# Loading the last 64 rows of the down weights once, and writing them to both partition halves during the split

**Trace summary.** How to read it: one execution, slowest core, us unless ns; L and a number is a source line. 1 busy time by engine, 2 the same in 40 slices (tenths; PEclk the granted TensorE clock), 3 DMA queues, 4 the chain that set the end, 5 groups by cost and what they waited for, 6 DMA issues and landing times.

```text
span 941.2 us, 20613 instructions
## 1 busy us (share of the span) xinstructions
PE 797.5 (85%) x4226; PEld 649.8 (69%) x4227; DVE 488.5 (52%) x1258; ACT 441.2 (47%) x982; POOL 391.9 (42%) x316
## 2 busy tenths in 40 slices
PE   7978878978518999998998898999889988899896
PEld 4544544546417788777777787777778777787785
DVE  4576756545414554554445545555455545554452
ACT  2524444541205545555455555555555555555552
POOL 1337666667752333333333333333333333333333
PEclk9979889878659999999999999999999999999999
DMA  8946564445648778878778777788877787687766
GB/s 270 365 164 239 215 223 186 183 175 226 239 172 220 179 167 190 188 171 211 176 172 177 177 179 171 171 193 185 209 175 174 183 209 183 162 185 188 163 125 114
DMA packets 108498, 180.19 MB, mean 191 GB/s; under 512 B 10400, under 2 KB 43936, under 8 KB 108480
## 3 DMA queue, kind: packets, MB, share of 16 engines
q0 software_dynamic: 30976, 73.48, 37.7%
q1 hardware_dynamic: 54448, 64.01, 22.0%
q10 hardware_dynamic: 23056, 42.49, 13.6%
HBM read 92.81 MB, written 87.13 MB: 191 GB/s over the span
## 4 chain that ended last, share of the span: by engine, by line
PE 45%; issue 14%; DVEq 10%; DVE 9%; ACTq 5%; ACT 5%; another core or an unknown queue 4%; POOL 4%; DMA 2%; SPq 1%; POOLq 0%
PE bank L1131 6%; PE bank L1132 6%; PE bank L1135 6%; DVEq L274 4%; PE bank L976 3%; PE bank L1102 3%; POOL x_sorted L376 3%; DVEq L901 3%; PE bank L1120 3%; DVE probT L923 2%; ACTq L274 2%; PE bank L1073 2%; PE bank L1153 2%; PE bank L1151 2%
## 5 line engine op out<-in xcount | busy, mean ns | idle before, releaser
L462 POOL DMA_INDIRECT out_dram<-ctx_all,tile_token x144 | 223.9, 1555 | 437.7 <-ACT ctx_all L615 293.8
L1131 PE MATMUL bank<-w_hi,xT_hi 128*128 x580 | 210.0, 362 | 19.4 <-ACT xT_hi L589 19.4
L1132 PE MATMUL bank<-w_lo,xT_hi 128*128 x580 | 195.9, 338 | 0.0
L376 POOL DMA_INDIRECT x_sorted<-xn_kept,slots x112 | 116.7, 1042 | 51.3 <-issue 33.8
L1135 PE MATMUL bank<-w_hi,xT_lo 128*128 x580 | 124.8, 336 | 0.0
L1131 PEld LDWEIGHTS bank<-w_hi,xT_hi 128*128 128x128 f32 x580 | 109.3, 188 | 21.9 <-issue 19.8
L615 ACT ACTIVATE ctx_all<-bank 128x512 f32<-128x512 f32 x144 | 86.1, 598 | 67.4 <-PE bank L1153 67.2
L607 ACT ACTIVATE probT<-bank 128x192 f32<-128x192 f32 x145 | 47.3, 326 | 138.6 <-PE bank L1135 80.2
L1132 PEld LDWEIGHTS bank<-w_lo,xT_hi 128*128 128x128 f32 x580 | 109.8, 189 | 0.0
L878 DVE TENSOR_TENSOR xT_lo<-bank,xT_hi 128x512 fp32r<-128x512 f32 x146 | 100.5, 688 | 14.5 <-ACT xT_hi L589 14.3
L589 ACT ACTIVATE xT_hi<-bank 128x512 fp32r<-128x512 f32 x146 | 87.0, 596 | 44.1 <-remote 32.1
(11 more groups left out here) (187 smaller groups left out, 1300.7 us busy)
## 6 DMA issues: line engine op xcount, KB each, us to landing
ctx_all<-x_sorted ACTq DMA_DIRECT2D x148, 272.5 KB
w_raw<-in_L_ffn_w_gate_dram SPq DMA_DIRECT2D x32, 384.0 KB
w_raw<-in_L_ffn_w_up_dram SPq DMA_DIRECT2D x32, 384.0 KB
x_sorted<-pad_rows SPq DMA_DIRECT2D x1, 8720.0 KB, 31.2
w_raw<-in_L_ffn_w_down_dram SPq DMA_DIRECT2D x32, 256.0 KB
w_raw<-in_L_ffn_w_down_dram SPq DMA_DIRECT2D x64, 128.0 KB
x_all<-in_x_dram SPq DMA_DIRECT2D x8, 512.0 KB
ctx_all<-in_ctx_dram SPq DMA_DIRECT2D x8, 512.0 KB
```

Of the source, the lines that this page charges most:

```text
L376: pool.indirect_dma_start(out=x_sorted, out_offset=bass.IndirectOffsetOnAxis(ap=to[:, u, k:k + 1], axis=0), in_=rows[:, u, :], in_offset=N ...
L462: pool.indirect_dma_start(out=out, out_offset=bass.IndirectOffsetOnAxis(ap=tile_token[:, i:i + 1], axis=0), in_=y_sb[:, i, :], in_offset=N ...
L1131: pe.matmul(out_gu, xT_hi[:, s, c * P:(c + 1) * P], gate_up(w_hi, c), start=(c == 0), stop=False)
L1132: pe.matmul(out_gu, xT_hi[:, s, c * P:(c + 1) * P], gate_up(w_lo, c), start=False, stop=False)
```

**Old kernel.**

| | us |
|---|---|
| median of 3 runs | 940.29 (936.77 to 940.78) |
| profiled execution, its own time | 942.89 |
| its span in the trace | 941.2 |
| TensorE matmul busy | 797.5 (85%) |
| VectorE busy | 488.5 (52%) |
| ScalarE busy | 441.2 (47%) |
| GpSimd busy | 391.9 (42%) |

**Reference program.**

```python
router_logits = xt @ gate_w.T
routing_weights = jax.nn.softmax(router_logits, axis=-1)
top_w, top_idx = jax.lax.top_k(routing_weights, 8)
...                                   # full_w: the 8 weights of a row, normalised, zero elsewhere
g = jax.nn.silu(jnp.einsum('th,ehi->eti', xt, w_gate))     # w_gate, w_up: 32 x 512 x 192
u = jnp.einsum('th,ehi->eti', xt, w_up)
y = jnp.einsum('eti,eih->eth', g * u, w_down)              # w_down: 32 x 192 x 512
out = jnp.einsum('eth,te->th', y, full_w)
```

**Patch.** The raw down weights are loaded by two transfers for each expert and not by three: the last 64 rows go to partitions 0 to 63 alone. The splits of the down weights are three instructions and not one on each engine: the 512 columns of the first 128 rows, then the 64 last rows to partitions 0 to 63, then the same raw rows to partitions 64 to 127. The counts of the load's semaphore go from 80 to 64 for each expert. The matmuls are the same.

```diff
+        def tail_rows(w, h, at):
+            return w[at:at + I2, bass.ds(h, 1), DA_END:WCOLS].rearrange("p a h -> p (a h)")
...
                 sp.dma_start(w_raw[:, s, GU_END:DA_END], w_down[bass.ds(e, 1), 0:P, :]...).then_inc(S["raw_loaded"], 16)
-                for at in (0, I2):
-                    sp.dma_start(w_raw[at:at + I2, s, DA_END:WCOLS], w_down[bass.ds(e, 1), P:I, :]...).then_inc(S["raw_loaded"], 16)
+                sp.dma_start(w_raw[0:I2, s, DA_END:WCOLS], w_down[bass.ds(e, 1), P:I, :]...).then_inc(S["raw_loaded"], 16)
...
             def split_down_hi(e, h):
-                wait_apart(act_e, "act_passed", (S["raw_loaded"], 80 * (e + 1)))
-                act_e.activation(split_cols(w_hi, h, GU_END, WCOLS), split_cols(w_raw, h, GU_END, WCOLS), ACT.Copy).then_inc(S["down_hi"], 1)
+                wait_apart(act_e, "act_passed", (S["raw_loaded"], 64 * (e + 1)))
+                act_e.activation(split_cols(w_hi, h, GU_END, DA_END), split_cols(w_raw, h, GU_END, DA_END), ACT.Copy)
+                act_e.activation(tail_rows(w_hi, h, 0), tail_rows(w_raw, h, 0), ACT.Copy)
+                act_e.activation(tail_rows(w_hi, h, I2), tail_rows(w_raw, h, 0), ACT.Copy).then_inc(S["down_hi"], 1)
...
             def split_down_lo(e, h):
                 wait_apart(dve, "dve_passed", (S["down_hi"], e + 1))
-                dve.tensor_tensor(split_cols(w_lo, h, GU_END, WCOLS), split_cols(w_raw, h, GU_END, WCOLS),
-                                  split_cols(w_hi, h, GU_END, WCOLS).bitcast(F32), ALU.subtract).then_inc(S["down_ready"], 1)
+                dve.tensor_tensor(split_cols(w_lo, h, GU_END, DA_END), split_cols(w_raw, h, GU_END, DA_END),
+                                  split_cols(w_hi, h, GU_END, DA_END).bitcast(F32), ALU.subtract)
+                dve.tensor_tensor(tail_rows(w_lo, h, 0), tail_rows(w_raw, h, 0), tail_rows(w_hi, h, 0).bitcast(F32), ALU.subtract)
+                dve.tensor_tensor(tail_rows(w_lo, h, I2), tail_rows(w_raw, h, 0), tail_rows(w_hi, h, 0).bitcast(F32), ALU.subtract).then_inc(S["down_ready"], 1)
```

More of the change, by code:

```diff
@@ L292, in load_raw @@
                 sp.dma_start(w_raw[:, s, GU_END:DA_END], w_down[bass.ds(e, 1), 0:P, :].rearrange("a p h -> (a p) h")).then_inc(S["raw_loaded"], 16)
-                for at in (0, I2):
-                    sp.dma_start(w_raw[at:at + I2, s, DA_END:WCOLS], w_down[bass.ds(e, 1), P:I, :].rearrange("a p h -> (a p) h")).then_inc(S["raw_loaded"], 16)
+                sp.dma_start(w_raw[0:I2, s, DA_END:WCOLS], w_down[bass.ds(e, 1), P:I, :].rearrange("a p h -> (a p) h")).then_inc(S["raw_loaded"], 16)
             def store_rows(b):
@@ L306, in _ @@
             load_batch(2)
-            sp.wait_ge(S["raw_loaded"], 80)
+            sp.wait_ge(S["raw_loaded"], 64)
             load_raw(1, 1)
@@ L329, in _ @@
                 sp.wait_ge(S["down_ready"], e - 1)
-                sp.wait_ge(S["raw_loaded"], 80 * e)
+                sp.wait_ge(S["raw_loaded"], 64 * e)
                 sp.wait_ge(S["xT_done"], 2 * e - 1)
@@ L335, in _ @@
                 for s in range(2):
-                    wait_apart(sp, "sp_passed", (S["gate_up_ready"], 2 * pair + s - 1), (S["down_ready"], 2 * pair + s - 1), (S["raw_loaded"], 160 * pair + 80 * s))
+                    wait_apart(sp, "sp_passed", (S["gate_up_ready"], 2 * pair + s - 1), (S["down_ready"], 2 * pair + s - 1), (S["raw_loaded"], 128 * pair + 64 * s))
                     load_raw(2 * pair + s, s)
@@ L407, in split_gate_up @@
             def split_gate_up(e, h):
-                wait_apart(pool, "pool_passed", (S["raw_loaded"], 80 * (e + 1)))
+                wait_apart(pool, "pool_passed", (S["raw_loaded"], 64 * (e + 1)))
                 raw, high, low = (split_cols(w, h, 0, GU_END) for w in (w_raw, w_hi, w_lo))
```

**Estimate beforehand.** The prediction took the expert stage as bound by TensorE, nearly full but stopping when VectorE's activation product comes late. 22 us added by VectorE's splits minus about 11 from the load gave +11 us: 951 us, range 937 to 961.

**Effect.** Slower: a run takes 1.7% more time than it did.

The kernel became slower: 956.16 us (median of 10 runs, 950.18 to 960.05) against 939.57 us (median of 10, 936.77 to 946.49). The ratio is 1.0173, with a 95% interval of 1.0139 to 1.0207: about 16 us.

What follows compares the result with a forecast made beforehand.

Steps and rivals of the forecast that it cites:

- the gain of 11 us: Expert load: one of five transfers goes, landing 0.6 us sooner; 18 waits of ScalarE, 27.7 us, give about 11 us back.
- the added term: VectorE's low down split, ahead of the activation product: +0.85 us per expert, 0.75 exposed, 30 times, so 22 us added.
- slack: Tile at 569.59 us: TensorE takes up VectorE's product without having waited; about 0.1 us of a longer split is absorbed.
- ScalarE's share: ScalarE's high down split: +0.75 us per expert, hidden because the product waits for VectorE's gate/up split after Silu ends.
- the forecast's own slope and fixed time: Cost of a ScalarE split pass: 0.83 ns per column with about 0.2 us fixed.
- The forecast's own example: Load issued at 503.91 us, landing at about 510.2, for which ScalarE's gate/up split was said to have waited.
- The strongest way to the other side: Load lands over 1.2 us earlier, all 27.7 us of waiting go, splits cost some 20: about 932 us; faster by over 0.5%: 0.13.

Runs made afterwards that it cites:

- the two full-height passes: Kernel before, with VectorE's low down split as two 128-partition passes of 512 columns instead of one of 1024: 940.27 us against 941.60 (ratio 0.9998).

**Why the kernel became slower, and where the forecast was right and wrong.**

The forecast was +11 us (951 us, range 937 to 961): 22 us added by VectorE's longer split, nothing by ScalarE's, 11 us won back by the shorter load. It came to +16.6 us (939.57 to 956.16). The direction holds, and so does the term that makes it; the gain of 11 us was wrong. That the time still came so close is in part luck: some 6 us that the forecast did not have came back elsewhere and stood in for half of the missing gain.

**The main cause.** VectorE writes the last 64 rows' low part twice, in two passes of their own, and a pass takes the time of its columns, whatever the partitions. The low down split of an expert so takes 1.99 us and not 1.23, 30 times, and it stands in VectorE's order ahead of the activation product (Silu's result times the up half and the row's weight) for which TensorE waits. With this part of the change alone, ScalarE's splits and the loads as before, the kernel took 958.26 us against 941.72 (ratio 1.0189), as much as with the whole change (1.0173).

**The size of the added term was right.** Three passes were put at 2.08 us, with 0.1 us of slack, so that 22 us were added over 30 experts. In the trace the three passes take 1.99 us from start to end, 0.76 more, and a tile with them grows from 4.01 to 4.69 us: 0.68 us, 20.4 us in all. The slack was there, about 0.08 us. In the kernel after:

```profile
524.75 0.41 DVE L930 SCALAR_TENSOR_TENSOR probT<-probT,ctx_all,bank 128x192 f32<-128x192 f32 x1
525.21 0.33 PE L1127 MATMUL bank<-ident,probT 128*128 128x128 f32 x1 [0.62 <-DVE probT L930]
526.15 0.29 DVE L913 TENSOR_TENSOR aA_lo<-bank,aA_hi 128x128 fp32r<-128x128 f32 x1 [0.39 <-ACT aB L603]
```

This is why only the slack absorbs anything: product, its transpose on TensorE (525.21), the high part of the result on ScalarE (L602, L603), its low part on VectorE (526.15), split and the next product form a ring. VectorE rests in it only 0.39 us ahead of the low part, as long as before, and that time is the transpose's and ScalarE's. What the split takes longer, the ring does.

That fewer partitions do not shorten a pass was said in the forecast from no row of the kernel before; the kernel after shows it, with 676 and 685 ns for 64 partitions and 693 for 128. The price of a column came from single passes of the kernel before, 1226 ns for 1024 columns and 1758 for 1536: 1.04 ns. The Trainium skill, Vector Engine (DVE) Microarchitecture Reference, section 5.2 "Measured stream behaviour on trn2", gives 1.0417 ns per column plus about 75 ns per instruction after overlap; the trace agrees, with 1.04 ns and, for one pass cut in two, 0.07 us.

**That ScalarE's share is hidden was right.** Its three passes take 1.80 us against 1.06. They were put at 1.8 us; the forecast's own slope and fixed time give 1.9, and the passes overlap by the rest, which the time does not feel. With them alone the kernel took 938.81 us against 941.72 (ratio 0.997, 0.9941 to 0.9999), and 140 tiles of the loop 632.4 us against 632.7, as Silu's result lies waiting for VectorE's gate/up split in the same tile anyway.

**The step that failed is the load's gain, and in it the wait.** It was put at 11 us: a load that lands 0.6 us sooner, at each of 18 waits of ScalarE's gate/up split that the trace puts down to the load, 27.7 us in all. With the shorter load alone (the last rows loaded once, the splits as before, the upper copy a constant) the kernel took 942.91 us against 941.72 (ratio 1.002, 0.9987 to 1.0053): no gain, or at most about 1 us. None of these waits was for the load, and the trace of before tells so:

```profile
294.38 0.37 SPq L290 DMA_DIRECT2D w_raw<-in_L_ffn_w_gate_dram  x1
...
309.73 0.38 SPq L290 DMA_DIRECT2D w_raw<-in_L_ffn_w_gate_dram  x1
...
320.56 1.49 ACT L565 ACTIVATE w_hi<-w_raw  x1 [1.66 <-DMA w_raw<-in_L_ffn_w_down_dram]
```

The two slots alternate, and a slot is loaded again when its expert has been split. So the load at 309.73, behind the last split of one expert, is for the expert after the next. The split at 320.56 is the next expert's, and what it needs is the load before, issued at 294.38, 26.2 us ahead. And SyncE issues a load only when the one before has landed: at 309.73 the weights for 320.56 were there, 9.2 us before ScalarE went idle. So it is in all 30 places. The next load is issued at least 5.2 us before ScalarE's idle time begins (2.0 at the first; the last has no next load, and the last landing is 14 us old). The releaser named is the semaphore's last event, and that one belonged to the next expert's load. The forecast's own example fell for the same: the load issued at 503.91 and landed at 510.2 is not that of the split at 510.39, whose weights were issued at 481.42.

What fills the idle time is ScalarE's own sequencer (ACTq), which works through registers and branches ahead of the split at 320.56. The chain of waits shows it (start us, length us, what):

```profile
318.59 0.31 ACTq L274
...
319.23 0.06 ACTq L601
...
319.48 0.49 ACTq L274
...
320.20 0.04 ACTq L604
...
320.27 0.04 ACTq L223
320.31 0.04 issue
320.35 0.02 ACTq L224
...
320.56 0.05 ACT w_hi L565
```

L274 reads from a table which expert to split, L601 and L604 are the branches on it, and L224 is the wait for the load. It starts 0.04 us behind the instruction ahead of it, here and in all 30 places, so it never held. From the start of the second table read (0.49 us) to the split it takes 0.97 to 1.09 us each time, whether the trace names the load or not. In the view of waits the same shows as two rows that had to be read together: 18 waits put down to the load, 1.54 us each, and 12 of the same instruction put down to "issue", 1.40 us each. No run took the table reads out, so what they cost the kernel is not measured.

**What came back instead.** With 20.4 us in the tiles with the low down split and 1.2 in those with both splits, no gain at all would have given about 22 us; 16 were seen. Of the 6 us between, 3.6 come back in the tiles with the high gate/up split (4.96 to 4.84 us), and these go in the main with VectorE's passes: 4.86 us with these passes alone, 4.91 with ScalarE's alone, 4.95 with the load alone. The split starts 2.60 us into such a tile in the kernel before and with the load alone, 2.52 in the kernel after and 2.53 with VectorE's passes alone; why ScalarE gets to it sooner was not separated. The other 2.2 us, in the plain tiles (4.05 to 4.01), cannot be told from the variation between executions: with the load alone they take 4.03, and the two plain tiles of 5.1 us in the kernel before take 4.1 there as in the kernel after.

**The strongest way to the other side** (932 us, all 27.7 us of waiting gone) rested on the same misread waits.

**What to carry to other kernels.**

A copy of rows in a second set of partitions costs an elementwise engine a full pass of its columns; ask where that pass stands in the engine's order, not how busy the engine is, as the same 0.75 us cost 20 us in all on VectorE and nothing on ScalarE. Before a shorter transfer is credited with a wait, find the issue of the very transfer that the wait needs: where transfers of one semaphore follow each other, the event just before an instruction can be the next one's. Then see whether the wait instruction itself held, or whether the engine's sequencer came to it late. A tile-by-tile table, sorted by what stands in the tile, places a loss of 2% to within about two microseconds.

**What the runs showed of the hardware that was not expected.**

The three passes on VectorE do not follow each other evenly: in all 30 places the second starts 0.61 us behind the first, the third 0.69 behind the second (means), and ScalarE's three show the same, 0.54 and 0.63 us. So the third pass starts only when the second (0.68 us) has ended, where the second overlaps with the first by 0.08 us, as the two full-height passes do (0.61). The third is the one that writes to partition 64 after writes to partition 0. The Trainium skill, VectorE: DVE Perf Modes, section "Two Vector instructions with no wait between them", says that an instruction is held until all earlier ones have finished when its output, or one of its inputs, starts in another group of 32 partitions than that of the instruction ahead. VectorE's trace agrees (0.69 against 0.61 us), where output and high part of the third pass both start at partition 64; that ScalarE does the same is seen here too (0.63 against 0.54), but no run here varied the partition alone. It makes some 0.08 of the 0.76 us.

The stage ahead of the loop moves more between executions than the loop does: the first tile with a gate/up split starts at 295.28 us in the profile of before, 292.49 in the one of after and 286.54 in the one with ScalarE's passes alone, while the loops of before and of that kernel agree within 0.3 us (632.7 and 632.4). Its ratio of 0.997 (0.9941 to 0.9999) is therefore not read as a gain.
